# A Mamba layer between two quantised FFNs: norm chains moved from GpSimd to ScalarE, and product pairs added on GpSimd in six channel tiles of a block

**Profiler page.** One profiled execution on the slowest core, in us unless ns is written; L12 is line 12 of the kernel. 1 busy time (PEld: TensorE's weight loads), 2 busy tenths in 40 slices (PEclk: granted clock), 3 DMA queues, 4 the chain that ended last, 5 costly groups with the idle time before them and its releaser, 6 DMA issues. The chain is left out here.

```text
span 4701.1 us, 37298 instructions
## 1 busy us (share of the span) xinstructions
PE 3854.4 (82%) x8720; PEld 1621.9 (34%) x8720; DVE 4195.7 (89%) x3437; ACT 2936.9 (62%) x5845; POOL 3859.3 (82%) x3610
## 2 busy tenths in 40 slices
PE   5677897979879797887979889797887979789766
PEld 2232333424333333333434333343333334333322
DVE  2599898999989899898999989899898999989993
ACT  2566666666666666666666666666666666666651
POOL 2488888988888888888888888888988889888793
PEclk7898998999989899998989999899998989899888
DMA  2302012120301213012121301212021121201200
GB/s 65 110 25 102 23 39 94 43 102 27 104 29 41 95 36 104 28 59 76 37 99 32 108 21 41 95 39 102 30 80 54 41 95 36 104 23 37 83 14 14
DMA packets 126155, 279.91 MB, mean 60 GB/s; under 512 B 23392, under 2 KB 23392, under 8 KB 125936
## 3 DMA queue, kind: packets, MB, share of 16 engines
q1 hardware_dynamic: 125936, 277.54, 17.6%
HBM read 242.85 MB, written 34.64 MB: 59 GB/s over the span
## 5 line engine op out<-in xcount | busy, mean ns | idle before, releaser
L519 POOL TENSOR_TENSOR bx<-u,b_all 128x1024 f32<-128x1024 f32 x1024 | 2409.7, 2356 | 402.0 <-DVE hs L1125 374.1
L1125 DVE TENSOR_TENSOR_SCAN hs<-hs,bx 128x1024 f32<-128x1024 f32 x1024 | 2344.4, 2289 | 204.1 <-POOL bx L519 179.3
L856 PE MATMUL ys<-prod,ident 128*128 128x512 f32 x3584 | 1756.8, 627 | 332.8 <-DVE prod L1102 251.1
L665 ACT ACTIVATE hs<-dt,neg_a 128x512 f32<-128x512 f32 x2048 | 1331.9, 682 | 33.0
L1102 DVE TENSOR_TENSOR prod<-hs,c_all 128x1024 f32<-128x1024 f32 x1024 | 1244.9, 1216 | 22.7 <-issue 7.8
L856 PEld LDWEIGHTS ys<-prod,ident 128*128 128x128 f32 x3584 | 681.3, 197 | 1293.3 <-issue 757.5
L661 ACT ACTIVATE states<-hs 128x2 f32<-128x2 f32 x1022 | 173.1, 169 | 1194.4 <-DVE prod L1102 1190.4
L816 PE MATMUL xb<-xnT,w_in 128*128 128x512 f32 x1024 | 464.7, 597 | 3.9 <-ACT zs L739 2.1
L816 PE MATMUL pre_bank<-xnT,w_in 128*128 128x512 f32 x1024 | 465.2, 597 | 3.0 <-ACT zs L739 2.9
L816 PE MATMUL post_bank<-w_out,zs 128*128 128x512 f32 x1024 | 460.1, 592 | 4.0 <-issue 1.6
L816 PE MATMUL pre_bank<-ffn_wT,pre_qT 128*128 128x512 f32 x512 | 320.9, 785 | 172.6 <-ACT xnT L718 170.9
(11 more groups left out here) (117 smaller groups left out, 3625.7 us busy)
## 6 DMA issues: line engine op xcount, KB each, us to landing
w_in<-in_L_attn_W_in SPq DMA_DIRECT2D x256, 256.0 KB, 2.6
b_all<-params_d SPq DMA_DIRECT2D x128, 512.0 KB, 7.1
c_all<-params_d SPq DMA_DIRECT2D x128, 512.0 KB, 7.0
pre_x<-in_L_attn_x SPq DMA_DIRECT2D x64, 256.0 KB, 2.9
skip_d<-pre_l SPq DMA_DIRECT2D x64, 256.0 KB, 2.0
post_x<-skip_d SPq DMA_DIRECT2D x64, 256.0 KB, 2.7
out_dram<-post_x SPq DMA_DIRECT2D x64, 256.0 KB, 2.1
dt_raw<-params_d SPq DMA_DIRECT2D x16, 256.0 KB, 3.5
```

Of the source, the lines that this page charges most:

```text
L519: pool.tensor_tensor(bx[:, (m + 1) % 2, :, :], u[:, k % 2, :].rearrange("p (o t) -> p o t", o=1).to_broadcast((P, 2, BT)), b_all[:, 2 * q: ...
L665: act.activation(hs[:, n % RING, h, :], dt[:, k % 2, :], ACT.Exp, scale=neg_a[:, k, 2 * q + h:2 * q + h + 1]).then_inc(decay_ready, 1)
L856: ins = pe.matmul(ys[:, :], ident[:, :], prod[:, pair % PRODS, h, :], start=i + h == 0, stop=i + h == PAIRS)
L1125: dve.tensor_tensor_scan(hs[:, m % RING, :, :].rearrange("p h t -> p (h t)"), hs[:, m % RING, :, :].rearrange("p h t -> p (h t)"), bx[:, m ...
```

**Timings so far.**

- time, median of 3 runs: 4698.96 us (4697.52 to 4700.6)
- profiled execution: time, span: 4702.85 us, 4701.1 us
- DVE busy: 4195.7 us, 89%
- POOL busy: 3859.3 us, 82%
- PE busy (granted clock 0.925): 3854.4 us, 82%
- ACT busy: 2936.9 us, 62%

**Computes.**

```python
# x: (4, 2048, 512) float32
x = x + 0.5 * ffn(layernorm(x))          # weights and activations rounded to a 6-bit grid in blocks of 32
x = x + mamba(layernorm(x))              # its own RMS norm, then 512 -> 2 x 1024 channels
x = x + 0.5 * ffn(layernorm(x))

def mamba(x):                            # 1024 channels, 16 states each
    xn = x / sqrt(mean(x * x) + 1e-6) * norm_w
    xc, z = split(xn @ W_in);  xc = silu(causal_conv4(xc) + conv_b)
    dt_raw, B, C = split(xc @ W_x);  dt = softplus(dt_raw * w_dt + b_dt)
    h[t] = exp(dt[t] * A) * h[t-1] + dt[t] * B[t] * xc[t]      # for each channel and state
    y[t] = sum over states (h[t] * C[t]) + xc[t] * D
    return (y * silu(z)) @ W_out + x
```

**Change tried.** Three norm chains (before the first FFN, before the Mamba layer, before the second FFN) leave POOL. ACT now computes the negated mean, the logarithm of the variance plus epsilon, the inverse root as the exponential of minus half of it, and the shift. POOL's list `ADDED` goes from channel tiles 3 to 6 of a block to channel tiles 1 to 6, with four pairs in each: 24 pairs of a block in place of 16.

```diff
-ADDED = [m for m in range(3 * PAIRS, 7 * PAIRS) if m % PAIRS in (0, 1, 2, 5)]
+ADDED = [m for m in range(PAIRS, SLOTS - PAIRS) if m % PAIRS in (0, 1, 2, 5)]
...
@@ POOL
-            def inverse_root(f, steps, t, first, scale, eps, out):
-                wait(pool, f.pool, t * steps + first - 1)
-                pool.tensor_scalar(f.ve[:, :], f.var, scale, eps, ALU.mult, ALU.add).then_inc(f.pool, 1)
-                pool.wait_ge(f.pool, t * steps + first)
-                pool.tensor_tensor(out[:, :], f.ve[:, :], minus_half[:, :], ALU.pow).then_inc(f.pool, 1)
...
             def pre_part(nb, par, m):
-                j = tile_starting(m, X_RSTD, PRE_STEP)
-                if j is not None:
-                    t = nb * TILES + j
-                    pool.wait_ge(pre.dve, t * PRE_DVE + MOMENTS)
-                    inverse_root(pre, FFN_POOL, t, VAR_EPS, pre.var_scale, LN_EPS, pre.rstd)
-                    shift(pre, t)
...
-                j = tile_starting(m, X_RES, PRE_STEP)
-                if j is not None:
-                    t = nb * TILES + j
-                    pool.wait_ge(mid.dve, t * MID_DVE + RESIDUAL2)
-                    pool.tensor_scalar(mid.minus_mean[:, :], mid.total[:, :], -1.0 / DM, None, ALU.mult)\
-                        .then_inc(mid.pool, 1)
-                j = tile_starting(m, X_RSTD2, PRE_STEP)
-                if j is not None:
-                    t = nb * TILES + j
-                    base = t * MID_POOL
-                    pool.wait_ge(mid.act, t * MID_ACT + SQUARED2)
-                    inverse_root(mid, MID_POOL, t, VAR_EPS2, 1.0 / DM, LN_EPS, mid.rstd)
-
-                    inverse_root(mid, MID_POOL, t, VAR_RMS, (1.0 + RMS_EPS) / DM, RMS_EPS * LN_EPS, mid.rrms)
...
             def post_part(pb, m):
-                j = tile_starting(m, Y_RES, POST_STEP)
...
-                    pool.tensor_scalar(post.mean, post.total[:, :], -1.0 / DM, None, ALU.mult).then_inc(post.mean_made, 1)
-                j = tile_starting(m, Y_RSTD, POST_STEP)
-                if j is not None:
-                    t = pb * TILES + j
-                    pool.wait_ge(post.squared, t + 1)
-                    inverse_root(post, FFN_POOL, t, VAR_EPS, post.var_scale, LN_EPS, post.rstd)
-                    shift(post, t)
...
@@ ACT
             def normalise(f, t, x):
 
-                act.wait_ge(f.pool, t * FFN_POOL + SHIFTED)
+                act.wait_ge(f.act, (t + 1) * (PRE_SHIFT if f is pre else POST_SHIFT))
...
+            def pre_norm(t):
+
+                base = t * PRE_SHIFT
+                act.wait_ge(pre.dve, t * PRE_DVE + MOMENTS)
+                act.activation(pre.minus_mean[:, :], pre.mv[:, 0:1], ACT.Copy, scale=-1.0).then_inc(pre.act, 1)
+                act.activation(pre.ln_var[:, :], pre.mv[:, 1:2], ACT.Ln, bias=ln_eps[:, :]).then_inc(pre.act, 1)
+                act.wait_ge(pre.act, base + PRE_LN)
+                act.activation(pre.rstd[:, :], pre.ln_var[:, :], ACT.Exp, scale=-0.5).then_inc(pre.act, 1)
+                act.wait_ge(pre.act, base + PRE_ROOT)
+                act.activation(pre.shift[:, :], pre.minus_mean[:, :], ACT.Copy, scale=pre.rstd[:, :]).then_inc(pre.act, 1)
...
+            def post_squares(t, x):
+
+                base = t * POST_SHIFT
+                act.wait_ge(post.dve, t * POST_DVE + POST_RESIDUAL)
+                act.activation(post.minus_mean[:, :], post.total[:, :], ACT.Copy, scale=-1.0 / DM).then_inc(post.act, 1)
+                act.wait_ge(post.act, base + POST_MEAN)
+                wait(act, post.trans, t)
+                act.activation(post.l[:, :], x[:, :], ACT.Square, bias=post.minus_mean[:, :],
+                               accum_out=post.squares[:, :]).then_inc(post.act, 1)
+
+            def post_norm(t):
...
+                act.activation(post.ln_var[:, :], post.squares[:, :], ACT.Ln, scale=1.0 / DM, bias=ln_eps[:, :])\
...
+                act.activation(post.rstd[:, :], post.ln_var[:, :], ACT.Exp, scale=-0.5).then_inc(post.act, 1)
...
+                act.activation(post.shift[:, :], post.minus_mean[:, :], ACT.Copy, scale=post.rstd[:, :])\
...
+            def mid_squares(nb, t):
+
+                base = t * MID_ACT
+                act.wait_ge(mid.dve, t * MID_DVE + RESIDUAL2)
+                act.activation(mid.minus_mean[:, :], mid.total[:, :], ACT.Copy, scale=-1.0 / DM).then_inc(mid.act, 1)
+                act.wait_ge(mid.act, base + MEAN2)
...
+                act.activation(mid.xn[:, :], mid.x[:, :], ACT.Square, bias=mid.minus_mean[:, :],
+                               accum_out=mid.squares[:, :]).then_inc(mid.act, 1)
+
+            def mid_norm(t):
+
+                base = t * MID_ACT
+                act.wait_ge(mid.act, base + SQUARES2)
+                act.activation(mid.ln_vars[:, 0:1], mid.squares[:, :], ACT.Ln, scale=1.0 / DM, bias=ln_eps[:, :])\
+                    .then_inc(mid.act, 1)
+                act.activation(mid.ln_vars[:, 1:2], mid.squares[:, :], ACT.Ln, scale=(1.0 + RMS_EPS) / DM,
+                               bias=ln_rms_eps[:, :]).then_inc(mid.act, 1)
+                act.wait_ge(mid.act, base + LN_RMS)
+                act.activation(mid.roots[:, :], mid.ln_vars[:, :], ACT.Exp, scale=-0.5).then_inc(mid.act, 1)
+                act.wait_ge(mid.act, base + ROOTS2)
+                act.activation(mid.shifts[:, :], mid.roots[:, :], ACT.Copy, scale=mid.minus_mean[:, :])\
+                    .then_inc(mid.act, 1)
+                act.activation(mid.gain[:, :], mid.roots[:, 0:1], ACT.Identity, bias=1.0).then_inc(mid.act, 1)
...
             def pre_part(nb, par, m):
+                j = tile_starting(m, X_RSTD, PRE_STEP)
+                if j is not None:
+                    pre_norm(nb * TILES + j)
...
                 j = tile_starting(m, X_SQUARE, PRE_STEP)
                 if j is not None:
+                    mid_squares(nb, nb * TILES + j)
+                j = tile_starting(m, X_NORM2, PRE_STEP)
+                if j is not None:
                     t = nb * TILES + j
...
+                    mid_norm(t)
+                    act.wait_ge(mid.act, t * MID_ACT + GAIN2)
...
                     j = tile_starting(m, Y_SQUARE, POST_STEP)
                     if j is not None:
                         t = (b - 1) * TILES + j
...
+                        post_squares(t, post.x[j % 2])
+                    j = tile_starting(m, Y_RSTD, POST_STEP)
+                    if j is not None:
+                        post_norm((b - 1) * TILES + j)
```

More of the change, by code:

```diff
@@ L72 @@
 POST_DVE = POST_RSCALE
-VAR_EPS, RSTD, SHIFTED, BIASED, SCALE, ROUNDED, DEQUANT = range(1, 8)
+BIASED, SCALE, ROUNDED, DEQUANT = range(1, 5)
 FFN_POOL = DEQUANT
-MINUS_MEAN, VAR_EPS2, RSTD2, VAR_RMS, RSTD_RMS, SHIFT, SHIFT_RMS, GAIN = range(1, 9)
-MID_POOL = GAIN
-SQUARED2, NORMED2, RMSED = 1, 2, 3
+PRE_MEAN, PRE_LN, PRE_ROOT, PRE_SHIFT = range(1, 5)
+POST_MEAN, POST_SQUARES, POST_LN, POST_ROOT, POST_SHIFT = range(1, 6)
+MEAN2, SQUARES2, LN2, LN_RMS, ROOTS2, SHIFTS2, GAIN2, NORMED2, RMSED = range(1, 10)
 MID_ACT = RMSED
@@ L107, in __init__ @@
             self.total = sb(f"{name}_total", [P, 1], f32)
[L108 to L111, removed]
+            self.squares = sb(f"{name}_squares", [P, 1], f32)
         else:
@@ L114, in __init__ @@
             self.mv = sb(f"{name}_mv", [P, 2], f32)
-            self.mean, self.mean_sign = self.mv[:, 0:1], -1.0
-            self.var, self.var_scale = self.mv[:, 1:2], 1.0
-        self.ve = sb(f"{name}_ve", [P, 1], f32)
+        self.minus_mean = sb(f"{name}_minus_mean", [P, 1], f32)
+        self.ln_var = sb(f"{name}_ln_var", [P, 1], f32)
         self.rstd = sb(f"{name}_rstd", [P, 1], f32)
         self.shift = sb(f"{name}_shift", [P, 1], f32)
+        self.act = sem(f"{name}_act")
         self.normed = sem(f"{name}_normed")
@@ L136, in __init__ @@
         self.total = sb("mid_total", [P, 1], f32)
[L137 to L140, removed]
+        self.squares = sb("mid_squares", [P, 1], f32)
         self.minus_mean = sb("mid_minus_mean", [P, 1], f32)
-        self.shift = sb("mid_shift", [P, 1], f32)
+        self.ln_vars = sb("mid_ln_vars", [P, 2], f32)
+        self.roots = sb("mid_roots", [P, 2], f32)
+        self.shifts = sb("mid_shifts", [P, 2], f32)
         self.gain = sb("mid_gain", [P, 1], f32)
-        self.shift_rms = sb("mid_shift_rms", [P, 1], f32)
         self.dve = sem("mid_dve")
         self.act = sem("mid_act")
-        self.pool = sem("mid_pool")
 def build(nc, x_d, norm_w_d, w_in_d, conv_w_d, conv_b_d, w_x_d, w_dt_d, b_dt_d, a_log_d, d_d, w_out_d,
@@ L179, in build @@
         d_par = sb("d_par", [P, CH])
-        minus_half = sb("minus_half", [P, 1])
+        ln_eps = sb("ln_eps", [P, 1])
+        ln_rms_eps = sb("ln_rms_eps", [P, 1])
         minus_tiny = sb("minus_tiny", [P, 1])
@@ L359, in pre_part @@
                         if f == 1:
-                            wait(sp, mid.pool, (nb + 1) * TILES * MID_POOL)
                             wait(sp, mid.act, (nb + 1) * TILES * MID_ACT)
```

(69 more changed lines are left out.)

**Effect.** Faster: a run takes 3.2% less time than it did.

| | before | after |
|---|---|---|
| time, median of the runs | 4698.4 us | 4550.3 us |
| ratio to before | 1 | 0.9684 (95% interval 0.9667 to 0.9700) |
| span of the profiled execution | 4701.1 us | 4548.1 us |
| DVE busy | 4195.7 us, 89% | 4191.2 us, 92% |
| POOL busy | 3859.3 us, 82% | 3732.5 us, 82% |

The account below looks back on a forecast made before the run. The prediction took VectorE (DVE) to bound the kernel. DVE's wait falls 5 and 2 us per block, late decays give back about 2.5: net 4.5 us by 14 blocks is 63 us, so 4636 us, between 4570 and 4705.

Parts of the forecast that it names:

- DVE bounds the kernel and waits for POOL's products bx, the scan's input: DVE is busy 4195.7 of 4701.1 us; its largest wait is 179.3 us, 108 times, for bx, early in a block.
- The relief: DVE's wait per block falls by some 5 us in channel tile 0 and by 2 in tiles 1 and 2.
- ACT's late decays: On ACT, decays that come late, 24.3 us in the whole run before, give back about 2.5 us per block.
- ACT's load: ACT gets fourteen operations of 0.19 us per token tile, about 2.7 us, with room except in slots with Silu.
- the prediction's strongest way to slower: Norm chains in ACT's queue delay decays and POOL's late additions hold TensorE; 3 us more per block than gained, 4740 us.
- All chains were counted alike, by their time on POOL: Per token tile, four powers of about 0.57 us and eleven small operations leave POOL, some 4.6 us.
- The additions were to be paid by the time that the chains free: Channel tiles 1 and 2: eight more additions cost POOL 10.2 us a block, 5 us taken and 5 given per tile.
- TensorE's relief: TensorE loses eight 128x512 products a block, and that is off the path.
- POOL's time and POOL's standing were both to count: POOL gains some 4.6 us of operations per token tile and the time it stood waiting inside the norm chains.

**Why the prediction was right on the mechanism and wrong on the size.**

The main cause of the measured 148 us: the second norm's chain, the one before the Mamba layer, left POOL. Moved alone, on the kernel before, it took 4704.3 us to 4516.5 us, a gain of 188 us. The additions of eight more product pairs a block, the other half of the change, cost 40 us of it: without them the kernel with all chains on ACT takes 4510.7 us in place of 4550.3 us.

**DVE bounds the kernel and waits for POOL's products bx, the scan's input.** Right. DVE's busy time hardly moved (4195.7 and 4191.2 us), and its wait for bx fell from 179.3 to 54.2 us. The Trainium skill, Perfetto Trace Analysis, section Optimization Strategy, says to look for the gaps on the most-contended engine and for what blocks there; this trace agrees, since three rows of DVE's waits (for bx, for decays and for the second FFN's scales `post_s`) net 145 of the 148 us.

**The relief was put at 5 us per block in the block's first channel tile and 2 us in the next two together, 98 us over 14 blocks.** This is the step that failed: DVE's wait for POOL was the right term, and its size was wrong. Over the whole run DVE's waits for POOL fell by 125.1 us (bx) and 44.0 us (the scales `post_s`), 169 us, even with the cost of the additions in it; without the additions they fell by 165 and 44 us. Per block, over the fourteen middle blocks, the wait for bx fell from 7.6 us to nothing in the first channel tile, where 5 were forecast, and in the next two only from 2.9 to 2.5 us, because of the additions (with all chains on ACT and the list of pairs as before it is 0.6). There the scales' wait went from 3.1 us to nothing. Over the twelve innermost blocks, a block became 8.9 us shorter (280.5 to 271.6), not 4.5. Three things made the forecast too small:

- The first channel tile was read from a stretch of 36 us that began 6.4 us after the tile's first scan. Cut at the scans' starts, the tile is 40.3 us long in that block, with 31.2 us of DVE work: 9.1 us idle, not 6.3. After the change it is 33.5 us.
- The gain was reckoned from POOL's load per channel tile. But bx is late in single slots (a block has 64, one scan each, eight to a channel tile): before the change slots 0, 7, 14 and 22 of a block took 7.14, 9.19, 7.58 and 5.15 us, and after it 3.46, 5.16, 4.61 and 3.46. These follow the four slots with the second norm's chain. Two of these late slots, 0 and 7, lie in the first channel tile. Here is slot 7 of one block, the waits from 2160 to 2178 us of the kernel before:

```profile
DVE hs L1125 <- POOL bx L519: 4.0, 1, 4.0
...
POOL mid_ve L439 <- ACT conv_in L701: 2.1, 1, 2.1
```

  POOL stood 2.1 us for ACT's Square, which was queued behind three Silus and two table loads of 1.28 us each, then spent 2.3 us on the chain; with both ahead of bx in its queue, DVE waited 4.0 us.
- DVE's wait for the scales, 46.2 us, was left out of the sum, though it was the second row of DVE's waits in the kernel before. With the second norm's chain alone moved, it fell to 2.2 us: the scales, too, stood behind that chain.

**ACT's late decays were to give back 2.5 us per block, 35 us.** The mechanism was right, the size high: DVE's wait for decays rose from 24.3 to 48.1 us, 1.5 us per block, most of it ahead of the scan behind slot 12, which became 1.0 us longer. ACT's load, put at fourteen operations of 0.19 us, 2.7 us per token tile, came out at 171.8 / 64 = 2.7 us of busy time, in part by luck: the operations took 186 to 295 ns each, 216 us or 3.4 us per token tile if added up, and the busy time is less because neighbouring operations overlap in the trace and a stretch counts once. Late decays were also the prediction's strongest way to slower; at 1.5 us per block they cost far less than POOL's relief gave. For one such operation the Trainium skill, ScalarE: Activation LUTs, section What ACT_TABLE_LOAD costs, gives 186 ns plus 0.83 ns per element with immediate operands, and some 93 ns for each pointer operand. The trace agrees within 20 ns: 187 ns for the first FFN's negated mean, 204 ns for the exponential, and 280 to 295 ns for the logarithm and the shift, which read a column as bias or scale.

**All chains were counted alike, by their time on POOL.** Wrong. The chains of the two FFNs take about half of the 4.6 us per token tile, but moving them too changed the time from 4516.5 to 4510.7 us, no difference outside the intervals. While the scans ran, moving them was a trade: DVE's wait for bx fell by another 21.8 us (35.7 to 13.9), its wait for decays rose by 19.2 us, and its wait in slot 4 by 8.5 us, a net loss of 6.7 us in the traces. What they gained was 11.5 us in the end, where the last FFN runs alone.

**The additions were to be paid by the time that the chains free, and TensorE's relief to be off the path.** Right in sign, but the cost had to be a term of its own: 39.5 us with the chains on ACT, 68 us with them on POOL. TensorE made eight fewer products a block, and its wait for the added pairs was 93.4 us, against 25.1 us with the list as before; the kernel is faster without them. TensorE was not wholly off the path: DVE's wait in slot 4, where the product with C stands behind TensorE's sum of the block's first pair, grew from 7.8 to 22.5 us, and the sum had no term for it. With the list of pairs as before it is 21.2 us, so the additions are not its cause; the cause stays open.

**POOL's time and POOL's standing were both to count.** Right. With the chain's eight operations put back on POOL on spare columns, without its waits for other engines, the kernel lost 120 us; with its two waits put back, without its operations, 58 us. Whether the two add up to what the whole chain costs in that kernel was not measured.

**The ends.** The sum had no term for the stretch before the first scan and behind the last. They gave 11.1 and 10.8 us of the 153 us between the spans.

What stays open: the pair-by-pair price of the additions. Other places for them were not tried.

**What to carry to other kernels.**

Read a late engine slot by slot, cut at the bound engine's own instructions; a stretch as long as the mean slot or tile hides the long ones. A short chain that waits for another engine, in the queue of the engine that feeds the bottleneck, can cost its own time and that wait each time it stands ahead of the next input: here 120 and 58 us, each put back alone. Other chains of the same queue can be worth nothing to move, when the engine that takes them feeds the bottleneck too. Sum every row in which the bottleneck waits for the relieved engine, and test the two halves of a double change apart: here one gave 192 us and the other took 40 of it back.

**What the runs showed of the hardware that was not expected.**

In the kernel before, the two one-column powers of the second norm's chain on POOL took 0.57 and 0.55 us, as part of eight one-column operations that take 2.3 us, about as long as the 128x1024 product bx (2.36 us). On ACT, in the kernel after, the same roots, as one logarithm each and one exponential for both, took 0.28 us per logarithm and 0.20 us for the exponential, and both functions were used there without a table load of their own: the count of table loads is the same before and after, 4 x 48 and one.
